# A two-layer attention and mixture-of-experts kernel: one fused order per engine, first token chunk dense through the first experts

### What does this kernel compute?

```python
x = x + xattn0(_layernorm(x), ctx)     # one head of 128; out = (x + attended) @ Wo.T + bo
x = x + ffn0(_layernorm(x))            # 8 experts 128->256->128, gelu, top 1, scaled by the softmax score
x = x + xattn1(_layernorm(x), ctx)     # 16 heads of 8, 32 keys, mask
x = x + ffn1(_layernorm(x))            # 16 experts of 96, top 4 of the best 2 of 4 groups, silu(g)*u*combine, and a shared one
```

```python
hact = jax.nn.silu(g) * u * combine[:, :, None]
y = jnp.einsum('nei,ehi->nh', hact, w2)
shared = jnp.einsum('ni,hi->nh', jax.nn.silu(x @ ws1.T) * (x @ ws3.T), ws2)
```

### What was edited?

All stages become one program: `ORDER` holds one list per engine (288 items on PE, 243 on ACT, 238 on DVE, 136 on POOL) from the first load to the end, and nothing is a loop any more.

- **First chunk dense.** Chunk 0 isn't sorted. Its 512 tokens go through all 8 first experts (`bh`, `by`: 16 fp32 matmuls over 512 columns each). A bf16 matmul adds -1e30 where a token has another expert, so that Gelu gives 0; one matmul on the one-hot rows gives the bias. It stands on PE between the routing of the other chunks. `T0` falls from 23 to 19, scatters and fetches from 16 to 12.
- **Sorted tiles in pairs**, between the first chunk's second attention. The 8 tiles of zeros are issued by SP, not ACT, ahead of 6 weight tiles; SP's first loads hold 1 MB more (`w1_all`), ahead of `pack_b`.
- **Row-group scores.** The scores of a chunk are 16 matmuls on 32 rows each (four heads), in four row groups, into four banks, and 4 mask matmuls on 32 rows. Softmax, turns and values then go by head group, for 4 tiles at once, with the same shapes as before.
- **One gate tile a chunk.** The rows of the 12 blocks are dealt so that each block holds 8 rows of every expert (`mixed`). All blocks have the same multiplier: one fp32 matmul a chunk (`e`), where it was 12.
- **Second product plain in chunks 0 and 1**: one fp32 matmul a block, no rounding; the gate product runs on POOL (`gm`) from an SBUF copy. Chunks 2 and 3 (`SPLIT_FROM`) keep the split in three, the gate product on DVE (`gate`).
- **Routing** of one chunk at a time, 28 operations; the fourth largest by `match_replace`, group sums as six pair sums and one maximum.
- POOL makes key and value blocks (before: DVE); masks and low halves of the weights start earlier. ACT alternates Exp, Gelu and Silu: its order asks for 27 changes of table, 13 of them between gu:0 and gu:26.

The order of PE around the places that the prediction cuts it at, and the core of the new functions:

```diff
+FIRST = 1
+LEFT = B - FIRST
+LT = LEFT * TPB
+T0 = LT + E0 - 1
+SPLIT_FROM = 2
+SCORE_BANKS = ((0, 3, 1, 7),) + 3 * ((6, 3, 5, 7),)
...
+        "... wturn:3 turn2:1 own:3 ohT:0 logit:1 mix:3 bh:0 turn2:2 bh:1 rank:1 bh:2 bh:3 bh:4 by:0 by:1 by:2 "
+        "logit:2 bh:5 bh:6 rank:2 turn2:3 bh:7 by:3 logit:3 by:4 by:5 bh:8 total:0 bh:9 bh:10 by:6 by:7 by:8 "
+        "move:0 rank:3 bh:11 ... by:15 xt:0 regs:0 "
+        "yturn:0 th:0 th:1 ty:0 v1:0 xt:1 v1:1 th:2 th:3 turn3:0 ty:1 q:0 xt:2 sc:0 th:4 th:5 ty:2 xt:3 th:6 "
...
+        "turn4:0 th:14 xt:9 th:15 ty:6 lg:0 th:16 th:17 ty:7 th:18 ty:8 gu:0 "
+        "ty:9 gu:1 snd:0 gt:0 gu:2 e:0 gu:3 snd:1 snd:2 gu:4 snd:3 turn3:1 gu:5 q:1 snd:4 sc:1 gu:6 snd:5 "
+        "gu:7 snd:6 at:4 at:5 av:4 av:5 at:6 turn3:2 at:7 av:6 gu:8 av:7 q:2 gu:9 snd:7 sc:2 snd:8 gu:10 "
...
+    "POOL": (
+        "rstd:0 rstd:1 rstd:2 wnorm:0 rstd:3 mask:0 mask:1 mask:2 mask:3 kblk:0 lgu:0 lgu:1 rstd2:0 kblk:1 "
+        "rstd2:1 kblk:2 kblk:3 rstd2:2 lgu:2 lgu:3 lgu:4 lgu:5 lgu:6 scatter:4 scatter:5 scatter:6 scatter:7 "
+        "lgu:7 rstd2:3 vblk:0 vblk:1 scatter:8 ... scatter:15 rstd3:0 vblk:2 vblk:3 an:0 an:1 an:2 an:3 "
+        "rstd4:0 lo4:0 fetch:4 fetch:5 fetch:6 fetch:7 fetch:8 fetch:9 gm:1 gm:2 rstd3:1 gm:3 fetch:10 ..."
...
+def block_row(q):
+    c, at = divmod(q, N1)
+    if c == B - 1:
+        return c, at
+    return c, (at - 1) % N1
...
+            sp.wait_ge(s.ends_ready, 1)
...
+            for e in range(E0):
+                sp.dma_start(xs_dram[bass.ds(ends[e], P), :], zeros[:, :]).then_inc(s.padded, 16)
             sp.wait_ge(s.table_ready, 1)
...
+                elif name == "bh":
+                    mm(bank[4 + c % 2][:, :], w1_all[:, e, k * P:(k + 1) * P], xT[:, 2, :], stop=False)
+                    mm(bank[4 + c % 2][:, :], rowsel[:, e, :], maskT0[:, :], start=False).then_inc(s.bh_mm, 1)
...
+                elif name == "by":
+                    pe.wait_ge(s.bh_ready, c + 1)
+                    mm(bank[6][:, :], w2_0[:, e, k * C:(k + 1) * C], h0[:, c % 3, :], start=False, stop=(c == R0 - 1))\
+                        .then_inc(s.by_mm, 1)
...
+                elif name == "sc":
+                    for r in range(4):
+                        mm(bank[score_bank(TPB * c + r)][:, :], onesb[heads(r), :], flat(maskrow[heads(r), c, :, :]), stop=False)
+                    for j in range(TPB):
+                        for r in range(4):
+                            last = mm(quarters(score_bank(TPB * c + r))[:, j, :], cut(qT[heads(r), c % 2, :], j),
+                                      flat(Kblk[heads(r), c, QH * r:QH * r + QH, :]), start=False, stop=(j == TPB - 1))
+                    last.then_inc(s.s1_mm, 1)
...
+                elif name == "gm":
+                    pool.wait_ge(s.up_ready, n + 1)
+                    pool.wait_ge(s.gx_ready, n // N1 + 1)
+                    if n >= 4:
+                        pool.wait_ge(s.snd_mm, n - 3)
+                    nc.gpsimd.tensor_tensor(hm[:, n % 4, :], act[:, n % 4, :], gx[:, n // N1 % 2, :],
+                                            ALU.mult).then_inc(s.hm_pool, 1)
...
+                elif name == "e":
+                    mm(bank[e_bank(c)][:, :], sel1, gT[:, c % 2, :]).then_inc(s.e1_mm, 1)
...
+                elif name == "gu":
+                    split_mm(bank[gate_bank(c)][0:m, :], gu1h[:, 0, rows], gu1l[:, 0, rows], xTh[:, b, :], xTl[:, b, :])
+                    if c >= 1:
+                        pe.wait_ge(s.up_ready, c if up_bank(c - 1) == up_bank(c) else c - 1)
+                    split_mm(bank[up_bank(c)][0:m, :], gu1h[:, 1, rows], gu1l[:, 1, rows], xTh[:, b, :], xTl[:, b, :])\
+                        .then_inc(s.gu_mm, 1)
...
+                    else:
+                        hm_done(pe, c)
+                        mm(bank[4][:, :], (ws2 if shared(c) else w2_1[:, r, :])[0:m], hm[0:m, c % 4, :],
+                           start=(k == 0), stop=(k == N1 - 1)).then_inc(s.snd_mm, 1)
...
+    def mixed(w):
+        v = np.asarray(w)
+        return v.reshape(E1, R1, PER1, v.shape[-1]).transpose(1, 0, 2, 3).reshape(E1 * I1, v.shape[-1])
```

More of the change, by code:

```diff
@@ L786, in _ @@
+            act_e.wait_ge(s.dve_const, 1)
+            nc.scalar.activation(warm[:, :], onesb[:, 0:1], ACT.Exp)
+            for name, n in order("ACT"):
+                stage(name, n)
         @block.gpsimd
@@ L917, in _ @@
+            link(nc.gpsimd.memset(mhalf[:, :], -0.5))
+            settle()
+            for name, n in order("POOL"):
+                stage(name, n)
         @block.vector
```

1779 lines of the change are left out of this document (853 added, 926 removed), and 65 rows, old and new, of tables (BANK7, ORDER, ORDER0).

### What does the profiler show before the change?

One profiled execution on the slowest core, in us unless ns is written; L12 is line 12 of the kernel. 1 busy time (PEld: TensorE's weight loads), 2 busy tenths in 40 slices (PEclk: granted clock), 3 DMA queues, 4 the chain that ended last, 5 costly groups with the idle time before them and its releaser, 6 DMA issues.

```text
span 359.4 us, 5059 instructions
## 1 busy us (share of the span) xinstructions
PE 278.5 (77%) x1433; PEld 213.9 (60%) x1439; DVE 206.5 (57%) x562; ACT 159.4 (44%) x330; POOL 182.5 (51%) x203
## 2 busy tenths in 40 slices
PE   6899679276695064768497679877499999999994
PEld 6788553075595021446365668543388878878872
DVE  4546651622336207566759975999546656555661
ACT  2926320933250034344464449644254445445442
POOL 6511776894002615564634337576445555555553
PEclk9968658679999558989789989999699999999998
DMA  7930015426631100000000000000000000000000
GB/s 223 423 104 1 25 51 139 110 68 163 156 110 47 37 15 8 22 16 15 0 0 2 1 0 3 0 1 0 3 0 29 2 1 29 0 0 0 29 0 29
DMA packets 15224, 16.71 MB, mean 46 GB/s; under 512 B 2002, under 2 KB 12866, under 8 KB 14946
## 3 DMA queue, kind: packets, MB, share of 16 engines
q1 hardware_dynamic: 9520, 11.55, 10.3%
q10 hardware_dynamic: 4658, 2.80, 2.5%
q0 software_dynamic: 1024, 2.10, 2.0%
HBM read 11.85 MB, written 4.59 MB: 46 GB/s over the span
## 4 chain that ended last, share of the span: by engine, by line
PE 37%; DVE 25%; issue 12%; DMA 7%; ACT 6%; another core or an unknown queue 4%; POOL 4%; ACTq 2%; SPq 1%; POOLq 1%; DVEq 1%
PE bank L1255 33%; DMA xs<-sorted_x 4%; ACT xn L573 3%; PE bank L1267 2%; DVE z L1100 2%; DVE st L930 2%; DVE sc L1095 2%; DVE x L1081 2%; ACTq L637 2%; DVE hm L1037 1%; DVE act L1220 1%; POOL rstd L803 1%; DMA x<-in_x 1%; DVE mx L1088 1%
## 5 line engine op out<-in xcount | busy, mean ns | idle before, releaser
L892 POOL TENSOR_TENSOR lring<-hm,hring 128x512 fp32r<-128x512 f32 x48 | 62.7, 1307 | 40.2 <-ACT hring L738 40.1
L1220 DVE TENSOR_TENSOR act<-act,bank 128x512 f32<-128x512 f32 x48 | 33.0, 687 | 41.4 <-ACT act L753 41.2
L753 ACT ACTIVATE act<-bank 128x512 f32<-128x512 f32 x48 | 28.7, 598 | 46.9 <-PE bank L1255 46.7
L1255 PE MATMUL bank<-xTh,gu1h 128*128 (+3 forms) x104 | 43.3, 416 | 2.2 <-DVE act L1220 2.2
L1255 PE MATMUL bank<-xTl,gu1h 128*128 (+3 forms) x104 | 41.7, 401 | 0.0
L1255 PE MATMUL bank<-xTh,gu1l 128*128 (+3 forms) x104 | 41.5, 399 | 0.0
L1267 PE MATMUL bank<-pack_a,xn 128*128 128x128 f32 x64 | 13.8, 355 | 33.5 <-ACT xn L573 33.4
L573 ACT ACTIVATE xn<-x,shift_of,rstd 128x128 f32<-128x128 f32 x64 | 26.3, 483 | 25.7 <-POOL shift_of L805 25.7
L738 ACT CAST hring<-hm 128x512 fp32r<-128x512 f32 x48 | 29.5, 615 | 9.4 <-POOL hm L903 9.4
L818 POOL DMA_INDIRECT xn<-sorted_y,home x16 | 15.9, 995 | 32.7 <-DMA sorted_y<-ys 29.5
L1267 PEld LDWEIGHTS bank<-pack_a,xn 128*128 128x128 f32 x64 | 9.4, 179 | 36.7 <-ACT xn L573 20.6
(11 more groups left out here) (220 smaller groups left out, 648.5 us busy)
## 6 DMA issues: line engine op xcount, KB each, us to landing
w<-in_w SPq DMA_DIRECT2D x23, 129.0 KB, 2.6
wf<-in_gu SPq DMA_DIRECT2D x1, 1632.0 KB, 14.8
xs<-sorted_x SPq DMA_DIRECT2D x23, 64.0 KB, 2.3
sorted_y<-ys ACTq DMA_DIRECT2D x11, 128.0 KB, 1.8
x<-in_x SPq DMA_DIRECT2D x4, 256.0 KB, 5.1
w<-in_w SPq DMA_DIRECT2D x1, 1024.0 KB, 9.6
out_x<-x SPq DMA_DIRECT2D x4, 256.0 KB, 2.0
w<-in_w SPq DMA_DIRECT2D x1, 768.0 KB, 14.9
```

What stands on the lines that cost most here:

```text
L753: nc.scalar.activation(act_slot(r)[0:m], bank[gate_bank(r, first)][0:m, :], ACT.Silu).then_inc(s.act_ready1, 1)
L892: nc.gpsimd.tensor_tensor(hml_slot(r)[0:m], hm_slot(r)[0:m], hmh_slot(r)[0:m].bitcast(F32), ALU.subtract).then_inc(s.hml_ready, 1)
L1220: nc.vector.tensor_tensor(act_slot(r), act_slot(r), bank[up_bank(r, first)][:, :], ALU.mult).then_inc(s.prod_ready1, 1)
L1255: return nc.tensor.matmul(dst, lhsT, rhs, start=start, stop=stop, skip_group_check=True)
```

### How long did it take before?

| | |
|---|---|
| median of 3 runs | 358.14 us (356.23 to 360.57) |
| span of the profiled execution | 359.4 us; the page gives no other time for it |
| mean granted clock of PE | 0.882 of full |
| busy share | PE 77%, PE weight loads 60%, DVE 57%, POOL 51%, ACT 44% |
| chain that ended last | PE 37%, DVE 25%, issue 12%, DMA 7%, ACT 6%, POOL 4% |
| instructions | 5059 |

### What did the forecast say?

Only some 100 of 359.4 us were taken as PE-bound, the rest as latency between successive stages. Parts of 40, 40, 37, 108 and 66.5 us end at 291.5; 1.3 off gives 290, range 268 to 318.

### What happened to the run time?

New time over old: 0.894, so faster.

The changed kernel takes 318.99 us (median of 4 runs, 318.29 to 320.23), the kernel before 358.72 us beside it (4 runs, 356.23 to 360.57): a ratio of 0.894, 95% interval 0.888 to 0.900. Forecast were 290 us (range 268 to 318). The direction was right, the gain was 40 us where 68 were forecast, and the time lies 1 us outside the range. One program's executions differ by the clock that they were granted, so each ratio here compares the faster executions of both kernels, and each median is over all of them. The profiled execution took 318.29 us; its span is 316.5 us, against 291.5 in the sum.

The account below looks back on a forecast made before the run.

Parts of the forecast that it names:

- Part 1: From the start to the first dense matmul (bh:0), forecast to be reached at 40 us.
- I add 2 us for what doesn't fit: Before the first dense matmul: moved items go into gaps of POOL and ACT between norms; 2 us added for the remainder.
- The upper bound of 6 us: Before the first dense matmul: most that moved items not fitting gaps could add, the size of one gap filled wrongly.
- part 3: First sorted tile to first expert block, 19 tiles with the first attention: 37 us, bounds 33 and 45.
- Part 2: Dense part, first dense matmul to first sorted tile: 40 us, PE through at 75.6, then waiting 4 us; high end 87.
- Part 4: Mixed stretch, gu:0 to gu:26, two expert chunks and three attentions: 108 us, PE work 98.2, bounds 95 and 130.
- The named wait: Mixed stretch: fetches wait for the last store and stand ahead of POOL's first gate product; PE waits 7 to 8 us.
- Part 5: Last two chunks with rounded matmuls, 59.0 us and 2.5 of waits, and an unchanged tail of 5.0: 66.5 us.
- PE packs better: Rival: row groups work at once (-3 in part 3, -10 in part 4), half the waits go; 274 us, chance 0.2.
- DVE and POOL disturb each other: Rival, mixed stretch: half of 84 routing operations and combines take 0.75 us more, DVE bounds it; 307 us, chance 0.2.
- The fixed orders don't overlap: Rival, mainly mixed stretch: engines stand at waits while work behind is ready; 381 us, table loads on top, chance 0.03.
- The tiles come late: Rival: SP at 1.3 us an issue, cold PE behind; first sorted tile at 87, part 3 at 42; 302 us, chance 0.06.

Follow-up runs that it names:

- run 12: Changed kernel with nothing but 14 wide filling matmuls, without use for the result, in its first part: 311.33 us, ratio 0.867.
- run 9: On top of run 1, 14 wide bf16 filling matmuls without use for the result, spread over the first part: 307.25 us, ratio 0.866.
- run 2: Changed kernel with VectorE's product on the second pack behind the routing weights' copy instead of ahead of the query bias, loads unchanged: 315.16 us.
- run 5: On top of run 1, SyncE issues and stays 4 weight tiles ahead, not 6 (LEAD0 = 4): 309.56 us, ratio 0.868.
- run 6: On top of run 5, all four orders changed between first sorted tile and first block, to set dependent items apart: 313.06 us.
- run 8: On top of run 7, VectorE makes the gate products of blocks 2, 3 and 5 of the first chunk: 306.9 us, ratio 0.853.
- run 3: Changed kernel with a chunk's 16 score matmuls issued row group by row group instead of turning through the four groups: 321.94 us.
- run 1: Changed kernel with SyncE issuing the small second pack before the 1 MB layer-0 weights instead of behind them: 306.25 us, ratio 0.856.
- run 11: Changed kernel with all five edits together: second pack first, wide fillings, LEAD0 = 4 with changed orders, small fillings, three gate products on VectorE: 300.15 us, ratio 0.841.
- run 7: On top of run 1, 30 small filling matmuls ahead of the second block and 16 ahead of the first gate's turns: 306.15 us, ratio 0.858.

### Why was the prediction right in direction and wrong in size?

**Part 1 (+7.7): "I add 2 us for what doesn't fit", and paces "all at the full clock".** Two things failed. The prediction named the 1 MB load ahead of the second pack, and gave it no price of its own; it did not look at who waits for the pack. VectorE's `bo16` waits for it ahead of the bias, and TensorE for the bias: 3.0 us (38.9 - 35.9, runs 12 and 9). And the clock: 47.7 - 38.9 = 8.8 us for 27.1 us at the half level. Other profiles give a like price: against 35.9 us with none (run 9), 40.2 with 13.7 us (run 2), 42.7 with 20.5 (run 5), 44.0 with 23.8 (run 6) and 47.6 with 29.5 (run 8). That is 0.31 to 0.40 us for each us at the half level, not 0.5; with the wait in it, run 3 (44.0 us, 20.2 at the half level) gives 0.25 against run 12. A likely reason is that part of the longer matmuls goes into gaps; I did not take it apart. Without both, part 1 is 35.9 us, 4.1 less than forecast: the moved items on POOL, ACT and PE did go into gaps, and `mix:3` at 37.11 already held low clock of its own (0.87 over the first 38 us of before, which is 9.9 us at the half level, an estimated 3 us at the price above). So +7.7 is 3.0 + 8.8 - 4.1. The upper bound of 6 us, "the size of one gap filled wrongly", was the right kind of row, but the clock stood in no bound of this part. The prediction's caveat ("where the clock falls to half, each pace doubles") was given to part 3 alone, where it did not happen.

**Part 2 (+2.3): right, by two errors against each other.** At the full clock it takes 40.7 us (runs 1, 9, 11), 0.7 from the forecast; the rest is a piece at the low clock (0.96 over 42.3 us). But the sum let TensorE finish at 75.6 - 40 = 35.6 us and wait 4 for the tiles. In truth its dense work takes 40.5 us of 40.7 and it waits for nothing. SyncE was sized too slow (0.81 an issue, measured 0.50), the dense products too fast: from start to start, the 16 `bh` pairs took 21.1 us in run 1 where the sum had 17.3.

**Part 3 (+10.2): the step that failed is "Sum 36.5 ... The latency of the chain is of the same length. 37 us".** Two lengths that are alike do not lie beside each other when the order puts the items of the chain next to each other on TensorE. The work was 36.6 us, as long as the sum, by errors against each other: the scores were 3.2 us too high in it (4.4, measured 1.22), the products of the 19 tiles 2.4 too low (20.1, and 22.5 from start to start), and the small terms some 1 us too low. On top stand 10.6 us of waits. Run 5 took 1.0 of them back, run 6 another 3.3, run 11 ended at 42.1 at the full clock. So about half of it is the orders, SyncE's lead among them; the other 5 us stay open. In run 11 the largest waits left are still those for Gelu (2.2 us in three) and for the copied tiles (1.3 us in two).

**Part 4 (+4.7): the step that failed is the waits, "7 to 8 us" and "2 more for the rest".** The work came out as summed: run 9, at nearly the full clock, has 97.0 us of it in 113.4, where the sum had 98.2. But that is two errors against each other. The 13.2 us for three chunks' scores are 3.7 (1.22 each), so 9.5 less. Most of this went to the changes between kinds of matmul: the first rounded matmul behind a plain one starts the next only after 0.31 us, not 0.232 (137.18 to 137.49 to 137.72), and up to 0.64 behind a plain second product, and each block here stands behind something else. Added up from start to start in run 11, blocks and second products take 64.5 us where the sum had 57.6 (36.1 and 21.5). The waits are 16.4 us in run 9, against 9.8. The named wait is there in kind: fetches wait for the last store until 142.69, and GpSimd is then the bound; TensorE waits 6.4 us for its gate products over all of part 4 of run 9 (5.9 up to 165 us in run 7), and run 8 took 2.6 us off the end. The sum had no term for the waits for VectorE's up products, 4.8 us, nor for those at the gates and in the attention, 4.7. In the changed kernel itself some of this is hidden: the low clock from 143.7 to 153.5 makes the matmuls longer and the waits shorter at no cost to the end (runs 1 and 9).

**Part 5 (+0.1) and the tail.** Every pace of the earlier trace rows held; from the last second product at 311.53 to the end are 5.0 us, as in the earlier trace rows.

**The rivals.** "PE packs better" named a mechanism that is there (row groups at once; without it 1.64 us more a chunk, run 3) and the wrong outcome. "DVE and POOL disturb each other": the trace has it, 1.19 and 1.22 us for a product that takes 0.23 otherwise, and at 270.06 GpSimd is within 5.07 us of products. This agrees with the rule of the Trainium skill (SBUF — State Buffer, Who interferes with whom) that the prediction used. It occurs in the mixed stretch too, but seldom: three of its 84 routing operations (at 201.44, 238.77 and 243.40, some 2.6 us more than their like) and one group of four adds (3.37 us at 175.24, where the two other groups take 1.13 and 1.14). The rival had half of them. VectorE is busy 77 us in part 4: the bound that the rival needed (113 us) did not come about. "The fixed orders don't overlap" was at work in part 3, at 10 us, not over all. "The tiles come late" has its sign fulfilled, the first sorted tile past 85 (90.00), but through part 1, not through SyncE. What no rival had is a low clock in a stretch where TensorE is busy all the time.

Some 10 of the 25 us (8.8 in part 1, 1.6 in part 2) are thus the clock, and the profile of before had announced it: its mean granted clock was 0.882. The changed kernel's is 0.926, that of run 11 1.000.

### What carries over to other kernels?

Take the pace of a stretch at the clock that the profile before shows for stretches like it, and keep the other level as a bound; then ask whether the stretch is PE's work at all, since the low clock under another engine's bound cost nothing here (part 4, behind the first gate). When two chains of equal length are to lie beside each other in a fixed order, look at each neighbouring pair: a product right behind the copy or the Gelu it needs was a wait of 0.3 to 0.9 us in the places shown. And when a big load is put ahead of a small one, list who waits for the small one, and what is queued behind that waiter.
